# First cross attention of a four-layer kernel: scores taken against the context itself, both projections multiplied once

### Which function is being tuned?

```python
def _L0_xattn_ref(q_in, k_v, Wq, bq, Wk, bk, Wv, bv):
    SCALE = EMBED ** (-0.5)
    q = q_in @ Wq + bq
    k = k_v @ Wk + bk
    v = k_v @ Wv + bv
    sim = jnp.einsum('bid,bjd->bij', q, k) * SCALE
    attn = jax.nn.softmax(sim, axis=-1)
    out = jnp.einsum('bij,bjd->bid', attn, v)
    return out
...
```

### What was edited?

With x̂ the normalised x and c the context, q k^T = (x̂ Wq + bq)(c Wk + bk)^T. After the change `mix` = Wq Wk^T is made once, the queries are x̂ mix + (bq Wk^T), and they are multiplied with the turned context; `far` holds bq Wk^T. What is left is a number per query, x̂ (Wq bk) + bq bk: `along` is Wq bk, repeated on all partitions, `both` is bq bk, and `dot` is the row sum of x̂ times `along`. This number is the same for all keys of a query; it is added to the row maximum and taken off again in the bias of the exponential. The key product and its eviction are gone. The weights arrive transposed from the host. The copy of the turned context waits for the scores of the batch before, as these now read it.

```diff
@@ -208,12 +208,18 @@
             last = v.bn_aggr(self.mv[:, u, c], self.st[:, u, c])
         last.then_inc(self.mv_rdy, 1)
 
-    def root(self, g, b, u):
+    def rstd_of(self, g, b, u):
         g.wait_ge(self.mv_rdy, b + 1)
         g.tensor_tensor(self.rstd[:, u], self.mv[:, u, :, 1], self.env.eps5[:], ALU.add).then_inc(self.var_rdy, 1)
         g.wait_ge(self.var_rdy, b + 1)
         g.tensor_tensor(self.rstd[:, u], self.rstd[:, u], self.env.mhalf[:, 0:C], ALU.pow).then_inc(self.rstd_rdy, 1)
+
+    def context(self, g, b, u):
         g.tensor_copy(self.cT[:, u], self.env.ctxT[:, b]).then_inc(self.cT_rdy, 1)
+
+    def root(self, g, b, u):
+        self.rstd_of(g, b, u)
+        self.context(g, b, u)
 
     def normalised(self, v, b, u):
         v.wait_ge(self.rstd_rdy, b + 1)
@@ -235,24 +241,28 @@
         sb = lambda n, s, d=F32: ctx.enter_context(nc.sbuf_tensor("A0" + n, s, d))
         bankA, bankB, bankC, bankD = ([env.bank(4 * u + j) for u in (0, 1)] for j in range(4))
         fr = BatchFront(nc, env, ctx, sem_, "a0", bankA)
-        wq, wk, wv = (sb(n, [P, C, D]) for n in ("wq", "wk", "wv"))
+        wqT, wkT, wv, mix = (sb(n, [P, C, D]) for n in ("wqT", "wkT", "wv", "mix"))
+        bk_all, along, far = sb("bk_all", [P, C, P]), sb("along", [P, D]), sb("far", [P, C])
+        xq, dot, top, off = sb("xq", [P, 2, C, D]), sb("dot", [P, 2, C]), sb("top", [P, 2, C]), sb("off", [P, 2, C])
+        both = sb("both", [P, 1])
         bq, bk = (sb(n, [P, C]) for n in ("bq", "bk"))
         bv = sb("bv", [P, D])
-        qT, kT, vt, pr, prT = (sb(n, [P, 2, C, D]) for n in ("qT", "kT", "v", "pr", "prT"))
+        qT, vt, pr, prT = (sb(n, [P, 2, C, D]) for n in ("qT", "v", "pr", "prT"))
         nm, rs, ri = sb("nm", [P, 2, C]), sb("rs", [P, 2, C]), sb("ri", [P, 2, C])
-        (q_in, w_in, q_mm, k_mm, v_mm, q_rdy, k_rdy, v_rdy, s_mm, nm_rdy, p_rdy, rec_rdy, ri_rdy, pT_mm, pT_rdy, o_mm,
+        (q_in, w_in, q_mm, v_mm, q_rdy, v_rdy, bk_rdy, mix_mm, mix_rdy, along_mm, along_rdy, dot_rdy, off_rdy, nmx_rdy, s_mm, nm_rdy, p_rdy, rec_rdy, ri_rdy, pT_mm, pT_rdy, o_mm,
          o_used) = (
-            sem_("a0_" + n) for n in ("q_in", "w_in", "q_mm", "k_mm", "v_mm", "q_rdy", "k_rdy", "v_rdy", "s_mm", "nm_rdy",
+            sem_("a0_" + n) for n in ("q_in", "w_in", "q_mm", "v_mm", "q_rdy", "v_rdy", "bk_rdy", "mix_mm", "mix_rdy",
+                                      "along_mm", "along_rdy", "dot_rdy", "off_rdy", "nmx_rdy", "s_mm", "nm_rdy",
                                       "p_rdy", "rec_rdy", "ri_rdy", "pT_mm", "pT_rdy", "o_mm", "o_used"))
         block = ctx.enter_context(nc.Block())
 
         @block.sync
         def _(sp):
-            load_weight(sp, wq[:], w["L0_xattn_Wq"], q_in)
+            load_weight(sp, wqT[:], w["L0_xattn_Wq"], q_in)
+            load_weight(sp, wkT[:], w["L0_xattn_Wk"], q_in)
             sp.dma_start(bq[:], w["L0_xattn_bq"]).then_inc(q_in, 16)
-            load_weight(sp, wk[:], w["L0_xattn_Wk"], w_in)
+            sp.dma_start(bk[:], w["L0_xattn_bk"]).then_inc(q_in, 16)
             load_weight(sp, wv[:], w["L0_xattn_Wv"], w_in)
-            sp.dma_start(bk[:], w["L0_xattn_bk"]).then_inc(w_in, 16)
             sp.dma_start(bv[:], rows(w["L0_xattn_bv"])).then_inc(w_in, 16)
 
         @block.gpsimd
@@ -263,8 +273,9 @@
             def slot(b, u):
                 if live(b + 3):
 
-                    g.wait_ge(v_mm, b + 2)
-                    fr.root(g, b + 3, 1 - u)
+                    fr.rstd_of(g, b + 3, 1 - u)
+                    g.wait_ge(s_mm, b + 2)
+                    fr.context(g, b + 3, 1 - u)
             slots(g, slot)
 
         @block.vector
@@ -272,9 +283,15 @@
             v.sem_inc(o_used, 2)
             fr.stats(v, 0, 0)
             fr.stats(v, 1, 1)
+            v.wait_ge(q_in, 64)
+            v.tensor_copy(bk_all[:], bk[:].unsqueeze(2).broadcast_to([P, C, P])).then_inc(bk_rdy, 1)
             fr.normalised(v, 0, 0)
             fr.normalised(v, 1, 1)
-            v.wait_ge(q_in, 32)
+            v.wait_ge(along_mm, 1)
+            v.tensor_scalar(along[:], bankC[0].rearrange("p c d -> p (c d)")[:, 0:D], scale, None, ALU.mult)
+            v.tensor_scalar(both[:], bankC[0][:, 1, 0:1], scale, None, ALU.mult)
+            v.tensor_scalar(far[:], bankC[0][:, 1, 1:1 + C], 1.0, None, ALU.mult).then_inc(along_rdy, 1)
+            v.wait_ge(along_rdy, 1)
 
             def add_up(b, u):
                 v.wait_ge(ri_rdy, b + 1)
@@ -291,8 +308,12 @@
                 if live(n):
                     v.wait_ge(q_mm, n + 1)
                     for c in range(C):
-                        last = v.tensor_scalar(qT[:, nu, c], bankB[nu][:, c], bq[:, c:c + 1], scale, ALU.add, ALU.mult)
+                        last = v.tensor_scalar(qT[:, nu, c], bankB[nu][:, c], far[:, c:c + 1], scale, ALU.add, ALU.mult)
                     last.then_inc(q_rdy, 1)
+                    for c in range(C):
+                        last = v.scalar_tensor_tensor(xq[:, nu, c], fr.xn[:, nu, c], 1.0, along[:], ALU.mult, ALU.mult,
+                                                      accum_out=dot[:, nu, c:c + 1])
+                    last.then_inc(dot_rdy, 1)
                 if live(b):
                     v.wait_ge(p_rdy, b + 1)
                     v.reciprocal(ri[:, u], rs[:, u]).then_inc(rec_rdy, 1)
@@ -302,7 +323,7 @@
                     fr.stats(v, b + 3, nu)
                 if live(n):
                     if isinstance(b, int) and b == -1:
-                        v.wait_ge(w_in, 64)
+                        v.wait_ge(w_in, 32)
                     v.wait_ge(v_mm, n + 1)
                     for c in range(C):
                         last = v.tensor_tensor(vt[:, nu, c], bankA[nu][:, c], bv[:], ALU.add)
@@ -311,22 +332,23 @@
                     fr.normalised(v, b + 3, nu)
                 if live(n):
                     v.wait_ge(s_mm, n + 1)
-                    v.tensor_reduce(nm[:, nu, :], bankB[nu], AX.X, ALU.max, negate=True).then_inc(nm_rdy, 1)
+                    v.tensor_reduce(top[:, nu], bankB[nu], AX.X, ALU.max).then_inc(nmx_rdy, 1)
+                    v.wait_ge(nmx_rdy, n + 1)
+
+                    v.scalar_tensor_tensor(off[:, nu], dot[:, nu], both[:], top[:, nu], ALU.add, ALU.add).then_inc(off_rdy, 1)
+                    v.wait_ge(off_rdy, n + 1)
+                    v.scalar_tensor_tensor(nm[:, nu], dot[:, nu], both[:], off[:, nu], ALU.add, ALU.subtract).then_inc(nm_rdy, 1)
             slots(v, slot)
             add_up(B - 1, (B - 1) % 2)
 
         @block.scalar
         def _(a):
+            a.wait_ge(mix_mm, 1)
+            a.activation(mix[:], bankC[1], ACT.Copy).then_inc(mix_rdy, 1)
             fr.turned(a, 0, 0)
-            a.wait_ge(w_in, 64)
 
             def slot(b, u):
                 n, nu = b + 1, 1 - u
-                if live(n):
-                    a.wait_ge(k_mm, n + 1)
-                    for c in range(C):
-                        last = a.activation(kT[:, nu, c], bankC[nu][:, c], ACT.Identity, bias=bk[:, c:c + 1])
-                    last.then_inc(k_rdy, 1)
                 if live(b + 2):
                     fr.turned(a, b + 2, u)
                 if live(b):
@@ -342,20 +364,29 @@
 
         @block.tensor
         def _(pe):
+            pe.wait_ge(q_in, 64)
+            product(pe, lambda m: bankC[1][:, m], lambda k, m: wqT[:, k, chunk(m)], lambda k: wkT[:, k]).then_inc(mix_mm, 1)
+            for m in range(C):
+                for k in range(C):
+                    pe.matmul(bankC[0][:, 1, 1 + m:2 + m], wkT[:, k, chunk(m)], bq[:, k:k + 1], start=(k == 0), stop=(k == C - 1))
+            pe.wait_ge(bk_rdy, 1)
+            for k in range(C):
+                pe.matmul(bankC[0][:, 1, 0:1], bk_all[:, k], bq[:, k:k + 1], start=(k == 0), stop=(k == C - 1))
+            for k in range(C):
+                last = pe.matmul(bankC[0][:, 0], bk_all[:, k], wqT[:, k], start=(k == 0), stop=(k == C - 1))
+            last.then_inc(along_mm, 1)
             fr.turn(pe, 0, 0)
-            pe.wait_ge(q_in, 32)
+            pe.wait_ge(mix_rdy, 1)
 
             def slot(b, u):
                 n, nu = b + 1, 1 - u
                 if live(n):
                     pe.wait_ge(fr.xnT_rdy, n + 1)
-                    product(pe, lambda m: bankB[nu][:, m], lambda k, m: wq[:, k, chunk(m)],
+                    product(pe, lambda m: bankB[nu][:, m], lambda k, m: mix[:, k, chunk(m)],
                             lambda k: fr.xnT[:, nu, k]).then_inc(q_mm, 1)
                     if isinstance(b, int) and b == -1:
-                        pe.wait_ge(w_in, 64)
+                        pe.wait_ge(w_in, 32)
                     pe.wait_ge(fr.cT_rdy, n + 1)
-                    product(pe, lambda m: bankC[nu][:, m], lambda k, m: wk[:, k, chunk(m)],
-                            lambda k: fr.cT[:, nu, k]).then_inc(k_mm, 1)
                     product(pe, lambda m: bankA[nu][:, m], lambda k, m: fr.cT[:, nu, k, chunk(m)],
```

(5 more changed lines are left out.)

### What does the profiler show before the change?

How to read it: one execution, slowest core, us unless ns; L and a number is a source line. 1 busy time by engine, 2 the same in 40 slices (tenths; PEclk the granted TensorE clock), 3 DMA queues, 4 the chain that set the end, 5 groups by cost and what they waited for, 6 DMA issues and landing times. The chain is left out here.

```text
span 3149.9 us, 58131 instructions
## 1 busy us (share of the span) xinstructions
PE 2890.9 (92%) x20825; PEld 2309.4 (73%) x20826; DVE 1708.3 (54%) x4515; ACT 1203.7 (38%) x2278; POOL 508.5 (16%) x820
## 2 busy tenths in 40 slices
PE   7979999999997999899789789999799989977998
PEld 6866666666665888788678656666588877777998
DVE  4546777777775011577666477777322237752111
ACT  1325555555553121454334435445333223322221
POOL 1111121111110000000455401110000011041111
PEclk9989999999998999999789889999899999958999
DMA  3049900000000443100214410000111100035553
GB/s 119 0 172 393 367 2 0 0 0 0 0 0 1 171 148 119 30 17 17 85 63 145 128 40 27 20 20 1 63 54 53 54 19 1 0 145 182 178 176 122
DMA packets 126689, 246.54 MB, mean 78 GB/s; under 512 B 17132, under 2 KB 76908, under 8 KB 120176
## 3 DMA queue, kind: packets, MB, share of 16 engines
q1 hardware_dynamic: 116688, 219.72, 20.2%
q0 software_dynamic: 9888, 25.38, 2.2%
HBM read 149.14 MB, written 97.75 MB: 78 GB/s over the span
## 5 line engine op out<-in xcount | busy, mean ns | idle before, releaser
L507 DVE TENSOR_REDUCE m0hnm<-banks 128x4 f32<-128x1024 f32 x256 | 312.9, 1222 | 173.8 <-PE banks L435 173.7
L534 ACT ACTIVATE m0hpT<-banks 128x1024 f32<-128x1024 f32 x256 | 263.1, 1028 | 356.1 <-PE banks L448 356.1
L435 PE MATMUL banks<-m0hk,m0hq 32*128 32x256 f32 x2048 | 293.3, 404 | 12.1 <-DVE m0hnm L507 11.7
L448 PE MATMUL banks<-m0hq,m0hk 32*128 32x256 f32 x2048 | 292.3, 402 | 1.1 <-ACT m0hpT L534 1.1
L532 ACT ACTIVATE a2hpT<-banks,a2hlow 128x512 f32<-128x512 f32 x256 | 162.2, 684 | 191.1 <-PE banks L448 191.1
L435 PEld LDWEIGHTS banks<-m0hk,m0hq 32*128 32x128 f32 x2048 | 176.5, 186 | 64.5 <-DVE m0hnm L507 33.4
L507 DVE TENSOR_REDUCE a2hnm<-banks 128x4 f32<-128x1024 f32 x128 | 156.6, 1223 | 87.5 <-PE banks L435 87.5
L448 PEld LDWEIGHTS banks<-m0hq,m0hk 32*128 32x128 f32 x2048 | 178.2, 185 | 2.1 <-issue 1.7
L435 PE MATMUL banks<-a2hk,a2hq 32*128 32x256 f32 x1024 | 147.8, 406 | 24.7 <-DVE a2hnm L507 24.6
L3083 PEld LDWEIGHTS banks<-E3xT,E3w 128*128 128x128 f32 x1248 | 147.8, 195 | 2.0
L3083 PE MATMUL banks<-E3xT,E3w 128*128 128x128 f32 x1248 | 147.9, 278 | 0.0
(11 more groups left out here) (479 smaller groups left out, 6430.8 us busy)
## 6 DMA issues: line engine op xcount, KB each, us to landing
E3w<-in_L_ffn_W_dram SPq DMA_DIRECT2D x47, 1024.0 KB, 4.9
slots<-M0pad SPq DMA_DIRECT2D x8, 4290.0 KB, 34.4
slots_x<-M0pad SPq DMA_DIRECT2D x8, 4290.0 KB, 36.4
E0w<-in_L_ffn_fw_dram SPq DMA_DIRECT2D x64, 512.0 KB
E2w<-in_L_ffn_w_dram SPq DMA_DIRECT2D x16, 1024.0 KB
E1xin<-slots SPq DMA_DIRECT2D x71, 130.0 KB
A2routed<-routed SPq DMA_DIRECT2D x16, 512.0 KB
E3xin<-slots_x SPq DMA_DIRECT2D x39, 130.0 KB
```

The lines of the kernel that those rows point to most:

```text
L435: ins = pe.matmul(self.scores[:, j, tc], self.q[strip(half, j), u, e, c, chunk(tc)], self.k[strip(half, j), u, e, c], start=True, stop=True)
L448: ins = pe.matmul(self.turned[:, j, kc], self.k[strip(half, j), u2, e2, c2, chunk(kc)], self.q[strip(half, j), u2, e2, c2], start=True, st ...
L507: v.tensor_reduce(self.nm[:, e, :, at:at + 33:32].rearrange("p c g -> p g c"), self.scores, AX.X, ALU.max, negate=True).then_inc(self.nm_r ...
L534: ins = a.activation(dst, self.turned, ACT.Exp)
```

### What were the times without the change?

| What | Value |
|---|---|
| Device time, median of 3 runs | 3126.3 us (3125.74 to 3130.65) |
| Profiled execution, its own time | 3151.78 us |
| Profiled execution, its span | 3149.9 us |
| Mean granted TensorE clock over the span | 0.951 |
| TensorE matmul busy over the span | 2890.9 us (92%) |
| VectorE, ScalarE, GpSimd busy | 1708.3 us (54%), 1203.7 us (38%), 508.5 us (16%) |
| First matmul of the stage, last operation of the stage | 34.39 us, 193.2 us |
| Granted clock at 180 to 200, 200 to 220, 220 to 240 us | 0.88, 0.67, 0.76 |

### What did the forecast say?

The prediction took TensorE to set the pace in the first cross attention. Its terms, -27.7 (key product) + 1.6 (waiting) + 4 (setup) + 0.5 (tail) = -21.6 us, gave 3104.7 us, range 3097 to 3115.

### Faster or slower?

Faster: a run takes 0.62% less time than it did.

The changed kernel took 3106.5 us in the median (3101.6 to 3110.6) against 3125.7 us (3122.4 to 3130.7) beside it: ratio 0.9938, 95% interval 0.9923 to 0.9954, so 19.4 us less, with an interval of 14 to 24 us. Its profiled execution took 3105.1 us, with a mean granted clock of 0.952. TensorE's matmul time fell from 2890.9 to 2854.4 us.

What follows compares the result with a forecast made beforehand.

Steps and rivals of the forecast that it cites:

- The product: First cross attention, TensorE: dropping the key product saves 16 x 1.73 = 27.7 us, a batch falling from 9.51 to 7.78 us.
- The added work: VectorE, per batch: two multiplies with a sum at 0.48 us each and two tiny operations of about 0.25 us, 1.4 us.
- The 1.6 us allowed for waiting: First cross attention: with VectorE tight at 6.9 of 7.78 us, 0.1 us of waiting per batch, 1.6 us in all.
- The setup: Stage start: first query product 6.5 us later, most of 2.7 us of slow first products absorbed, net cost 4 us.
- The longer way from the last row maximum: Tail of the first cross attention: the longer way to the row maximum adds 0.5 us.
- The strongest rival: First cross attention: VectorE's fixed order sets the pace, 9.3 us or more per batch, 3128 us; no chance of its own.
- The other rival: Next stage: another 20 us at granted clock 0.67 costs 6.6 us, giving 3111 us; no chance of its own.

### Why was the prediction right in its sum and sign, and where its terms were off?

The main cause of the measured outcome is the key product that TensorE no longer makes. TensorE worked without a gap in this stage, and the product took 1.73 us of each batch's 9.51. In the changed kernel a batch takes 7.78 us, and the program 3106.5 us against 3125.7. With the product alone left out of the kernel before, and nothing added, a batch took the same 7.78 us and the program 3099.6 us (ratio to the kernel before 0.9923, 0.9907 to 0.9940); with a product whose result nobody reads put back in its place in the changed kernel, a batch took 9.51 us again and the program 3135.5 us (ratio 1.0034, 1.0022 to 1.0045).

1. The product was forecast to give 16 x 1.73 = 27.7 us. That was right as a mechanism and a little small: left out alone it made the stage 28.5 to 29.1 us shorter, as the first batch's product ran at the slow pace of the beginning (2.66 and 2.15 us in two profiles of the kernel before) and the step to the next stage became 0.35 us shorter. A page of the Trainium skill, "FP8 and Floating Point Precision", section "TensorE Precision Notes", says that true FP32 takes four passes through the array. By that, as an estimate that assumes one column per cycle at 2.4 GHz, four products of 256 columns take 4 x 4 x 256 / 2.4 = 1707 ns; the trace agrees, with 1.73 us at granted clock 1.00.

2. VectorE was said to come from 5.4 to 6.9 us of a batch of 7.78, with 0.1 us per batch lost. Nothing was lost: with all of its added work left out of the changed kernel the batch stayed at 7.78 us. (The stage stayed at 139.6 us too, but only because a slower setup in that execution hid the 0.5 us that the end of the stage gained.) VectorE was busy for 6.1 us, not 6.9. The added work was put at 0.96 + 0.5 = 1.46 us (the prediction says 1.4) and came to 1.0: without it VectorE was busy for 5.0 us. The two multiplies with a sum follow each other at 0.34 us, 0.68 in all instead of 0.96. And the old work became 0.4 us shorter, 0.25 of it in the normalisation, which fell from 0.99 to 0.74 us; that was not foreseen (below). The 1.6 us allowed for waiting were the term to strike.

3. The setup was forecast to delay the first query product by 6.5 us, of which the slow first products would give back 2.7, net 4. The delay was 6.2 us. With nothing made at the start the stage took 134.77 us against 139.64, so it cost 4.9 us in that trace; only the first product there ran slow (3.32 us) and the second did not, so less came back. In three other kernels with the same setup its slow pace held longer, and the first scores came 0.5, 2.5 and 2.7 us later than in the changed kernel (what their edits add to the first batch taken off), so the term is 5 to 7.6 us, not 4. The longer way from the last row maximum was put at 0.5 us and measured 0.5 us.

4. These errors go against each other, and the stage fell by 23.2 to 23.8 us where 21.6 were forecast. The program fell by 19.4 us. So the forecast of 3104.7 us, 1.8 us from the measured 3106.5, is closer than its terms, and that closeness is luck: the terms' errors cancel in part, and the prediction had nothing for the rest of the program. The total is 0.6 to 7.1 us above what the stage alone would give, in each of the six kernels with a changed stage, the one in which the stage had become longer too. But the interval of each total is 3.4 to 6.6 us to either side, and the six are not independent: they share two profiles of the kernel before, and four of them were timed against the same executions of it. Differences of this size are seen in single executions. The stage behind took 826 to 827 us in four profiles and 830 to 831 us in the other four, with a granted clock of 0.74 to 0.82 against 0.57 to 0.59 from 800 to 820 us into it, and the kernel before showed both lengths; the attention stages of layers 1 and 2 vary by 4 and 9 us as well. Whether the changed kernels meet the longer ones more often, whether the slower setup makes up the rest, or whether it is chance, stays open.

5. The strongest rival, VectorE as the pace at 9.3 us or more per batch, did not come, but it was not far away. With four more multiplies with a sum on VectorE per batch, 1.38 us of work, TensorE waited for the evicted queries, a batch took 8.16 and 8.66 us in turn, and the program took 3119.7 us (ratio 0.9979), so two thirds of the gain were gone. The other rival, a longer low clock at the start of the next stage, did not come: in the first four windows of 10 us of that stage the granted clock was 0.58, 0.74, 0.60 and 0.88 in the changed kernel and 0.54, 0.77, 0.57 and 0.75 in the kernel before, and 1.00 in the next window in both. (The 0.67 that the prediction took for the first 20 us is of 200 to 220 us, and the stage began at 194.44.) What differed in that stage's length lay at its end.

### What carries over to other kernels?

Where one engine works without a gap through a stage, an operation removed from it is worth its start-to-start time per turn, here 1.73 us of 9.51, and work moved to an engine beside it is free up to that engine's idle time minus the waits that stay. Count that idle time in the shorter turn, and leave out waits for a third engine and what a loop costs between turns: of VectorE's 1.6 us idle, about 0.75 could be used, an estimate from the kernel with 1.38 us more work on it, whose batch grew by 0.63 us on average. Count added operations by their start-to-start times too, as durations overlap. A setup that is made once is paid in part at the pace of the stage's first microseconds, which here was half of the later one, and gives back only part of that, as the products behind it no longer run at that pace.

### What did the runs show of the hardware that was not expected?

The normalisation became shorter though nothing in it changed. These are its rows over 45 to 160 us (shortest, median and longest, in ns), first of the kernel before, then of the changed one, then of the changed one with four more multiplies with a sum per batch on VectorE:

```profile
L101 DVE TENSOR_SCALAR a0xn<-x_all,a0mv,a0rstd x26: 400/535/670, 45.5 to 158.1; 128x256 f32 x20, 128x256 f32<-128x256 f32 x6
```

```profile
L101 DVE TENSOR_SCALAR a0xn<-x_all,a0mv,a0rstd x28: 404/412/761, 48.2 to 147.8; 128x256 f32 x20, 128x256 f32<-128x256 f32 x8
```

```profile
L101 DVE TENSOR_SCALAR a0xn<-x_all,a0mv,a0rstd x27: 399/667/670, 51.9 to 159.5; 128x256 f32 x20, 128x256 f32<-128x256 f32 x7
```

In the kernel before, GpSimd's copy of the context began at 109.85 us and the normalisation at 109.94, and one of each pair of normalisations took about 0.67 us in place of 0.40. In the changed kernel the copy waits for the scores: it began at 109.08 us, the pair ran from 108.53 to 109.27, and a normalisation took 0.41 us in the median. With the four more multiplies on VectorE the copy (100.73 us) and the normalisation (100.82 us) met again, and the 0.67 us were back. In the five kernels in which the copy did not begin ahead of the normalisation the median is 0.41 us. So a copy of 128x512 on GpSimd that had begun first cost VectorE's subtract-and-multiply with two scalars 0.27 us. In the changed kernel the two overlap for 0.19 us the other way round: the second normalisation had begun, at 108.86 us, and kept its 0.41 us, and the copy took 0.66 us instead of the 0.61 it takes where it meets none. The Trainium skill, "SBUF — State Buffer", section "Who interferes with whom", says that VectorE's tensor_scalar can take the port pair that it shares with GpSimd and that the one who comes second is blocked; the trace agrees in that the later one of the two was the longer one, 0.67 against 0.40 us for the normalisation and 0.66 against 0.61 for the copy.

The multiply with a sum is followed by an instruction of its own that reads the sum, 0.08 us each. The Trainium skill, "VectorE: DVE Perf Modes", section "Two Vector instructions with no wait between them", says that an operation which also writes its accumulator is two instructions; the trace agrees, and the next multiply began 0.34 us after the first, in the same moment as the read, so the read cost no time of its own.

TensorE's first product in the stage ran at half of the later pace in every profile, 3.3 to 3.6 us against 1.73, after about 6 to 7 us in which TensorE did at most one turn of 1.1 us, though the windows around it show a granted clock of 1.00, which is the level of 2.4 GHz. How long the slow part lasted differed between executions of the same setup: the product of the query weights with the key bias took 2.05 us in two of them and 1.11 us in the other two. No run here shows why.
